# Seven gate and up products of 128 columns per expert slot in place of eight of 112

## The chip, the cores and the metric

The kernel runs on one core of a Trainium2 chip. What counts is the device time of one execution in microseconds (us). The kernel before took 1852.67 us, the median of 3 runs (1850.11 to 1852.83 us). A second execution, recorded by the hardware profiler, gives the trace that is read here.

## The reference, cut to what matters

The program computes three layers on 2048 tokens of width 128: a block with a mixture of experts, a plain attention layer, and the block with the experts once more, each behind a layer norm. All is float32. The change touches the experts alone:

```
probs = softmax(h @ router_w)                  # 8 experts
topv, topi = top_k(probs, 2); topv /= sum(topv)
gate = einsum('bsd,edm->bsem', h, w_gate)      # w_gate [8, 128, 448]
up   = einsum('bsd,edm->bsem', h, w_up)        # w_up   [8, 128, 448]
act  = silu(gate) * up * weights               # only the two chosen experts count
moe  = einsum('bsem,emd->bsd', act, w_down)    # w_down [8, 448, 128]
```

The hidden width is 448, which is 4 times 112 and also 3 times 128 plus 64.

## The kernel before

The program is one loop over the three layers (`nc.Fori(0, NLAYER)`). Each layer has an attention part, whose order of work is written out by a planner (`core_schedule`), and the expert part runs in layers 0 and 2 only. The change leaves the planner and the attention alone.

In the expert part, the 4096 pairs of a token and an expert are sorted by expert into 39 slots (`NSLOT`) of 128 rows, each with one expert. GpSimd gathers the 128 token rows of a slot by an indirect DMA (L1114) and, at the slot's end, scatters 128 result rows (L1127). All engines run a hand-written software pipeline over the slots; the order on each engine is the order of the code, and semaphores tie the engines together.

For slot i, TensorE (PE) does in this order: the transpose of the tile of slot i+1 (`turn`, L1160); the eight gate and up products of slot i (L1179), each with 112 columns of weights held in the array and the 128 tokens moving through it, four into one PSUM bank (gate) and four into the next (up); and the four down products of slot i-1 (L1191), which hold 112 rows by 128 tokens of the activation and add into one PSUM tile. A float32 product of this kind runs as two passes, each with its own weight load (PEld in the trace), so a slot has 1 + 16 + 8 = 25 passes.

ScalarE (ACT) copies the transposed tile (L1202), copies and scales the 896 weight columns of the next slot's expert from `wgu` into the buffer `wcur` (L1209), and takes the silu of the gate bank (L1225). VectorE (DVE) multiplies silu by the up bank into `atb` (L1266, semaphore `act_ready`), works out the row weights (L1254) and scales the finished rows (L1276, semaphore `out_copied`), for which GpSimd's scatter waits. PE's down products wait for `act_ready`, its gate products for the copied weights and tile.

The weights of all experts are loaded once, in layer 0, by four DMAs that SyncE (SP) issues among the attention's own small DMAs: the list `bulk`, one entry each at the events `maxout` 8 to 11 (L549). Those small DMAs (L533, L535) carry the row maxima of a chunk of queries, and the six of L398 load the operands of the next group of heads.

Of the kernel before, what the change touches and what calls it, by code (L numbers as in the profile page):

```python
# [12 lines left out]
T, D = 2048, 128  # L13
# [7 lines left out]
KROWS = 96  # L21
GUARD = 9 * HD
E, M = 8, 448
MC, MR = 4, 112
NLAYER = 3
SCALE = float(1.0 / np.sqrt(np.float32(HD)))
MASKED = -1e30
# [139 lines left out]
def macaron_kernel(nc, x_in, w5, b4, vecs, wo_w, rope, router, w_gate, w_up, w_down, out):  # L167
# [26 lines left out]
    wos = sb("wos", [128, D + 1])  # L194
    rts = sb("rts", [128, E])
    wgu = sb("wgu", [128, E, 2 * M])
    wds = sb("wds", [128, E, MC, D])

    h2 = arena[:, 0:TT * (D + TOPK)].rearrange("p (t d) -> p t d", d=D + TOPK)
    top_w = h2[:, :, D:D + TOPK]  # L200
# [46 lines left out]
    ps = nc.alloc_psum_tensor("ps", [128, 8, CH], F32)  # L247

    pflat = probs[:, :, :, :].rearrange("p a h t -> p (a h t)")
    sgb = [pflat[0:MR, i * CH:(i + 1) * CH] for i in (0, 1)]  # L250
    atb = [pflat[0:MR, i * CH:(i + 1) * CH] for i in (2, 3)]
    wcur = pflat[:, 4 * CH:4 * CH + 4 * M].rearrange("p (b m) -> p b m", b=2)

# [228 lines left out]
    with nc.Fori(0, NLAYER) as layer:  # L483

        with nc.Block() as block:

            @block.sync
            def _(sp):
                one = bass.ds(layer, 1)

                def load_table(c):
                    sp.dma_start(rtab[:, :, c * CH:(c + 1) * CH],
                                 rope[one].rearrange("o p a t -> (o p) a t")[:, :, c * CH:(c + 1) * CH]
                                 ).then_inc(table_loaded[c], 16)

                sp.wait_ge(variance_ready, 1)
                load_table(0)
                load_table(1)
                sp.dma_start(vbc[:, :, :].rearrange("p v d -> p (v d)"),
                             vecs[one].broadcast_to([128, D])).then_inc(vectors_loaded, 16)  # L500
                load_table(2)
                load_table(3)
                sp.dma_start(wos[:, :], wo_w[one].rearrange("o p d -> (o p) d")).then_inc(wo_loaded, 16)

                def load_first(c):
                    for i in (2 * c, 2 * c + 1):
                        sp.wait_ge(parts_stored[i % PB], stored(i))
                    load_operands(sp, 0, slice(c * CH, (c + 1) * CH), chunk_loaded[c])

                for c in range(NC):  # L510
                    cols = slice(c * CH, (c + 1) * CH)
                    sp.wait_ge(part2_ready, 2 * c + 1)
                    sp.dma_start(qsplit[:, :, cols].rearrange("l p t -> p l t"), parts(2 * c)).then_inc(parts_stored[2 * c % PB], 16)
                    sp.wait_ge(part2_ready, 2 * c + 2)
                    sp.dma_start(ksplit[0:3, :, cols].rearrange("l p t -> p l t"),
                                 parts(2 * c + 1)).then_inc(parts_stored[(2 * c + 1) % PB], 16)
                    sp.dma_start(ksplit[3:5, :, cols].rearrange("l p t -> p l t"),
                                 parts(2 * c + 1)[:, 0:2, :]).then_inc(parts_stored[(2 * c + 1) % PB], 16)
                    if c:
                        load_first(c - 1)  # L520

                bulk = [(rts[:, :], router), (wgu[:, :, 0:M], w_gate.rearrange("e d m -> d e m")),
                        (wgu[:, :, M:2 * M], w_up.rearrange("e d m -> d e m")),
                        (wds[0:MR, :, :, :], w_down.rearrange("e (c p) d -> p e c d", p=MR))]
                for ev in events:
                    if ev[0] == "maxout":
                        j = ev[1]
                        g, c = chunks[j]
                        sp.wait_ge(guard_split, j + 1)
                        if j >= MD:  # L530
                            sp.wait_ge(guard_ready[j % MD], 16 * (j // MD))

                        sp.dma_start(guard[j % MD].rearrange("l r t -> r l t"), m3[:, j % MD, :, :]).then_inc(guard_stored[j % MD], 16)  # L533
                        sp.wait_ge(guard_stored[j % MD], 16 * (j // MD + 1))
                        sp.dma_start(qa[GUARD:GUARD + 3, g % 2, :, c * CH:(c + 1) * CH],  # L535
                                     guard[j % MD].rearrange("l (h q) t -> l h (q t)", h=HPG)).then_inc(guard_ready[j % MD], 16)

                        if j == 0:
                            load_first(NC - 1)  # L540
                        elif j == 1:
                            sp.wait_ge(guard_zeroed, 1)
                            load_operands(sp, 1, slice(0, T), group_loaded[1])

                        if BULK <= j < BULK + len(bulk):
                            dst, src = bulk[j - BULK]
                            loaded = weights_loaded if j > BULK else router_loaded
                            with sp.If(layer == 0):
                                sp.dma_start(dst, src).then_inc(loaded, 16)  # L549
                    elif ev[0] == "reload" and ev[1] + 2 < NG:  # L550

                        sp.wait_ge(guard_zeroed, ev[1] + 2)
                        load_operands(sp, ev[1] + 2, slice(0, T), group_loaded[ev[1] + 2])
                sp.wait_ge(weights_scaled, 2)
                sp.dma_start(b4s[:, :], b4[one].rearrange("o p w -> (o p) w")).then_inc(next_loaded, 16)
                sp.wait_ge(output_normalised, len(chunks))
                sp.dma_start(w5s[:, :, :], w5[one].rearrange("o p w d -> (o p) w d")).then_inc(next_loaded, 16)
                sp.wait_ge(next_loaded, 32)
# [377 lines left out]
        with nc.Block() as block:  # L936
# [218 lines left out]
            def _(pe):  # L1155
# [4 lines left out]
                    pe.transpose(ps[:, 7, 0:128], xring[:, u % XR, 0:D], identf[:, :]).then_inc(tile_turned, 1)  # L1160

                with pe.If(layer != 1):
                    pe.wait_ge(weights_loaded, 48)
                    pe.wait_ge(weights_scaled, 2)
                    pe.wait_ge(experts_found, 1)
                    turn(0)
# [1 line left out]
                    for i in range(NSLOT + 1):  # L1168
                        if 1 <= i and i + 1 < NSLOT:
                            turn(i + 1)  # L1170
                        if i < NSLOT:
                            experts.append(pe.value_load(eti[0:1, i:i + 1], min_val=0, max_val=E - 1))
                            pe.wait_ge(expert_copied, i + 1)
                            pe.wait_ge(tile_copied, i + 1)
                            if i >= 2:
                                pe.wait_ge(act_ready, i - 1)
                            for b in (0, 1):
                                for k in range(MC):
                                    ins = pe.matmul(ps[0:MR, 2 * (i % 2) + b, k * 128:(k + 1) * 128],  # L1179
                                                    wcur[:, i % 2, b * M + k * MR:b * M + (k + 1) * MR],  # L1180
                                                    xt[:, i % 2, :], start=True, stop=True)
                                ins.then_inc(gate_up_ready, 1)
                        if i == 0:
                            turn(1)
                        if i >= 1:
                            u = i - 1
                            pe.wait_ge(act_ready, u + 1)
                            if u >= 2:
                                pe.wait_ge(out_copied, u - 1)
                            for k in range(MC):  # L1190
                                ins = pe.matmul(ps[:, 4 + u % 2, 0:D], atb[u % 2][:, k * 128:(k + 1) * 128],  # L1191
                                                wds[0:MR, bass.ds(experts[u], 1), k, :].rearrange("p o d -> p (o d)"),
                                                start=k == 0, stop=k == MC - 1)
                            ins.then_inc(down_ready, 1)

            @block.scalar
            def _(act):
# [6 lines left out]
                with act.If(layer != 1):  # L1204
# [4 lines left out]
                        act.activation(wcur[:, u % 2, :], wgu[:, bass.ds(expert, 1), :].rearrange("p o m -> p (o m)"),  # L1209
                                       ACT.Copy, scale=ln2s[:, 0:1]).then_inc(expert_copied, 1)  # L1210

                    act.wait_ge(weights_loaded, 48)
                    act.wait_ge(experts_found, 1)
                    copy_expert(0)
                    copy_expert(1)
# [2 lines left out]
                    for i in range(NSLOT):  # L1218
# [2 lines left out]
                            copy_expert(i + 1)  # L1221
                        act.wait_ge(gate_up_ready, 2 * i + 1)
                        if i >= 2:
                            act.wait_ge(act_ready, i - 1)
                        act.activation(sgb[i % 2], ps[0:MR, 2 * (i % 2), :], ACT.Silu).then_inc(silu_ready, 1)  # L1225
                        if i == 0:
                            copy_turned(1)

# [14 lines left out]
            def _(dve):  # L1243
                with dve.If(layer != 1):
# [15 lines left out]
                    for i in range(NSLOT + 1):  # L1260
                        if i < NSLOT:
                            dve.wait_ge(silu_ready, i + 1)
                            dve.wait_ge(gate_up_ready, 2 * i + 2)
                            if i >= 2:
                                dve.wait_ge(down_ready, i - 1)
                            dve.tensor_tensor(atb[i % 2], sgb[i % 2], ps[0:MR, 2 * (i % 2) + 1, :],  # L1266
                                              ALU.mult).then_inc(act_ready, 1)
                            if i + 1 < NSLOT:
                                weight(i + 1)
                        if i >= 1:  # L1270
# [99 lines left out]
```

## Time and profile before

| what | value |
|---|---|
| median of 3 runs | 1852.67 us (1850.11 to 1852.83) |
| profiled execution, its own time | 1852.81 us |
| its span, first to last instruction | 1851.2 us |
| PE busy | 1656.6 us, 89% of the span |
| PEld busy | 767.0 us, 41% |
| DVE busy | 1358.2 us, 73% |
| ACT busy | 1135.7 us, 61% |
| POOL (GpSimd) busy | 429.6 us, 23% |
| mean granted PE clock | 0.92 of full |
| first expert part (layer 0) | PE's slots from 540.4 us to 653.7 us |
| second expert part (layer 2) | PE's slots from 1717.9 us on |

The profiled execution lies within the spread of the three runs, 0.14 us over their median. Its own time is 1.6 us more than its span. The rows are in microseconds unless marked ns; an engine's busy share says how long it worked, not whether anything waited for it, and a PE matmul's recorded end is modelled, so that the starts of neighbouring rows tell its pace better than their lengths.

### The profile page before, as it was taken

What the parts mean: (1) busy time and instruction counts of PE and PEld (TensorE: products, weight loads), DVE (VectorE), ACT (ScalarE), POOL (GpSimd) and SP (SyncE); (2) the same over time, 40 slices, a digit from 0 to 9 for tenths busy, and PEclk for the clock granted to TensorE, in tenths of its full rate; (3) what the DMA queues carried; (4) which work ended last, traced back from release to release, by engine and by line L of the source; (5) the groups of instructions that cost most, each with busy time, mean ns of one, the idle gap of its engine ahead of it and who ended that gap; (6) DMA issues with size and microseconds to landing.
All of it is one profiled execution on the core that took longest, in us unless ns stands there. A gap on an engine that the chain in (4) does not pass through costs nothing. (4 is left out here: it accounts for less than half of the span.)

```text
span 1851.2 us, 31726 instructions
## 1 busy us (share of the span) xinstructions
PE 1656.6 (89%) x11226; PEld 767.0 (41%) x11226; DVE 1358.2 (73%) x2852; ACT 1135.7 (61%) x2403; POOL 429.6 (23%) x485
## 2 busy tenths in 40 slices
PE   5899999999949947999999999678999999995895
PEld 3333333333339923333333332333333333332895
DVE  7888999988163348889999983288899999844333
ACT  5355777677836633457777678344567776785464
POOL 6103201101127615031001020150311020200673
PEclk9788999999959967889999999778899999997898
DMA  5400203300011134200202000242002020000113
GB/s 155 115 4 3 53 3 97 77 2 1 9 35 47 46 97 143 53 2 2 53 2 53 2 2 2 60 143 53 2 2 53 2 53 3 2 2 31 38 47 89
DMA packets 49468, 75.72 MB, mean 41 GB/s; under 512 B 9527, under 2 KB 39804, under 8 KB 47736
## 3 DMA queue, kind: packets, MB, share of 16 engines
q1 hardware_dynamic: 43144, 61.94, 12.8%
q0 software_dynamic: 4992, 9.40, 2.1%
q8 instruction: 99, 1.62, 0.4%
q10 hardware_dynamic: 1152, 2.10, 0.3%
q14 instruction: 81, 0.66, 0.1%
HBM read 52.86 MB, written 21.46 MB: 40 GB/s over the span
## 5 line engine op out<-in xcount | busy, mean ns | idle before, releaser
L782 ACT ACTIVATE probs<-ps 128x512 f32<-128x512 f32 (+3 forms) x1920 | 879.0, 543 | 470.0 <-PE ps L915 468.4
L624 DVE TENSOR_REDUCE mpart<-ps 128x1 f32<-128x512 f32 (+3 forms) x1680 | 1015.0, 666 | 114.0 <-PE ps L869 63.1
L869 PE MATMUL ps<-ka,qa 96*128 96x512 bf16 (+3 forms) x1920 | 671.2, 372 | 35.9 <-DMA ka<-ksplit 23.3
L915 PE MATMUL ps<-qa,ka 96*128 96x512 bf16 (+3 forms) x1920 | 616.1, 357 | 1.0 <-DMA qa<-guard 0.3
L928 PE MATMUL ps<-probs,vv 128*9 128x512 f32 (+3 forms) x3840 | 441.9, 532 | 8.8 <-ACT probs L782 8.1
L731 POOL TENSOR_SCALAR_AFFINE_SELECT probs<-probs 128x512 f32<-128x512 f32 x192 | 121.8, 634 | 1166.8 <-ACT probs L782 1166.8
L869 PEld LDWEIGHTS ps<-ka,qa 96*128 96x128 bf16 x1920 | 192.2, 101 | 479.8 <-DVE mpart L624 335.9
L915 PEld LDWEIGHTS ps<-qa,ka 96*128 96x128 bf16 x1920 | 183.7, 100 | 186.5 <-ACT probs L782 69.2
L872 PE MATMUL ps<-mask_rows,identb 128*128 128x128 bf16 x768 | 162.3, 236 | 0.0
L1266 DVE TENSOR_TENSOR probs<-probs,ps 112x512 f32<-112x512 f32 x78 | 53.7, 688 | 144.4 <-ACT probs L1225 126.6
L1179 PE MATMUL ps<-hT,probs 128*112 128x128 f32 x1248 | 155.9, 280 | 1.8 <-ACT hT L1202 1.8
L1179 PEld LDWEIGHTS ps<-hT,probs 128*112 128x112 f32 x1248 | 148.1, 184 | 2.8 <-issue 2.8
L928 PEld LDWEIGHTS ps<-probs,vv 128*9 128x9 f32 x3840 | 57.7, 88 | 157.8 <-ACT probs L782 114.7
L1209 ACT ACTIVATE probs<-wgu,ln2s 128x896 f32 x78 | 81.0, 1042 | 46.1 <-issue 30.6
L1114 POOL DMA_INDIRECT arena<-tokens,from_row x78 | 76.8, 984 | 92.7 <-DVE from_row L1088 69.5
L649 DVE RECIPROCAL rden<-ps 128x16 f32<-128x16 f32 x48 | 12.0, 251 | 112.3 <-PE ps L883 111.9
L872 PEld LDWEIGHTS ps<-mask_rows,identb 128*128 128x128 bf16 x768 | 80.6, 105 | 29.2 <-issue 2.3
L1127 POOL DMA_INDIRECT results<-hT,to_row x78 | 78.5, 1007 | 58.9 <-issue 29.9
L1191 PE MATMUL ps<-wds,probs 112*128 x624 | 82.6, 275 | 0.1
L1191 PEld LDWEIGHTS ps<-wds,probs 112*128 112x128 f32 x624 | 75.9, 192 | 0.4 <-issue 0.4
L1202 ACT ACTIVATE hT<-ps 128x128 f32<-128x128 f32 x78 | 21.6, 277 | 64.9 <-PE ps L1160 64.9
L802 PE MATMUL ps<-identf,onat 128*128 128x128 f32 x48 | 9.1, 321 | 53.5 <-DVE onat L577 53.5
(179 smaller groups left out, 945.5 us busy)
## 6 DMA issues: line engine op xcount, KB each, us to landing
qa<-qsplit SPq DMA_DIRECT2D x27, 384.0 KB
ka<-ksplit SPq DMA_DIRECT2D x27, 384.0 KB
probs<-rope SPq DMA_DIRECT2D x12, 512.0 KB, 6.4
qa<-qsplit SPq DMA_DIRECT2D x36, 96.0 KB
ka<-ksplit SPq DMA_DIRECT2D x36, 96.0 KB
qsplit<-arena SPq DMA_DIRECT2D x6, 384.0 KB, 3.1
ksplit<-arena SPq DMA_DIRECT2D x6, 384.0 KB, 2.9
tokens<-arena SPq DMA_DIRECT2D x2, 1040.0 KB, 3.9
```

What stands on the lines that cost most here:

```text
L624: dve.tensor_reduce(mpart[:, j % MD, h0:h0 + some, qt, kc], ps[:, bank, 0:some * w].rearrange("p (h w) -> p h w", h=some), axis=AX.X, op=A ...
L731: pool.affine_select(out=own, in_=own, compare_op=ALU.is_ge, fill=0.0, base=0, pattern=[[0, HPG], [1, 128]], channel_multiplier=-1).then_i ...
L782: act.activation(probs[:, s % 2, h, 0:n], ps[:, u % SB, 0:n], ACT.Exp, scale=SCALE).then_inc(probs_ready, 1)
L869: ins = pe.matmul(dst, qa[0:KROWS, b, h0 + k, tile * 128:(tile + 1) * 128], ka[0:KROWS, b, h0 + k, kc * CH:kc * CH + n], start=True, stop= ...
L872: ins = pe.matmul(dst[:, n - 128:n], identb[:, :], mask_rows[:, :], start=False, stop=True)
L915: pe.matmul(dst, ka[0:KROWS, b, h, kt * 128:(kt + 1) * 128], qa[0:KROWS, b, h, c * CH + q0:(c + 1) * CH], start=True, stop=True).then_inc( ...
L928: ins = pe.matmul(ps[32 * h:32 * h + HD + 1, SB + MB, q0:CH], vv[:, kt, g * HPG + h, :], probs[:, s % 2, h, 0:CH - q0], start=kt == 0, sto ...
L1114: pool.indirect_dma_start(xring[:, u % XR, :], None, tokens, bass.IndirectOffsetOnAxis(ap=from_row[:, u:u + 1], axis=0)).then_inc(tile_loa ...
L1127: pool.indirect_dma_start(results, bass.IndirectOffsetOnAxis(ap=to_row[:, u:u + 1], axis=0), obuf[:, u % OR, :], None, bounds_check=TOPK * ...
L1179: ins = pe.matmul(ps[0:MR, 2 * (i % 2) + b, k * 128:(k + 1) * 128], wcur[:, i % 2, b * M + k * MR:b * M + (k + 1) * MR], xt[:, i % 2, :], ...
L1191: ins = pe.matmul(ps[:, 4 + u % 2, 0:D], atb[u % 2][:, k * 128:(k + 1) * 128], wds[0:MR, bass.ds(experts[u], 1), k, :].rearrange("p o d -> ...
L1209: act.activation(wcur[:, u % 2, :], wgu[:, bass.ds(expert, 1), :].rearrange("p o m -> p (o m)"), ACT.Copy, scale=ln2s[:, 0:1]).then_inc(ex ...
```

## The change

The gate and up columns of an expert are laid out anew in `wgu`: 384 columns of gate, 384 of up, then the last 64 of gate and the last 64 of up. A slot then has seven products of 128 weight columns: three of gate and one mixed into the gate bank, whose rows 0 to 63 of PSUM are gate and 64 to 127 are up, and three of up into the up bank. `gate_up_ready` is raised after the mixed product and after the last one of up, twice per slot as before.

DVE's product is split: 64 rows by 128 columns, with silu in rows 0 to 63 and up read from PSUM rows 64 to 127, and then 128 rows by 384 columns. Each raises `act_ready`, and all waits for it count in twos.

The down weights lie in `wds` as three blocks of 128 rows and one of 64. There are still four down products per slot; three hold 128 rows, and the fourth 64.
The load list `bulk` has nine entries in place of four, issued as one at event 8 and two each at the events 9 to 12, and the waits for `weights_loaded` count 128 in place of 48.

```diff
-MC, MR = 4, 112
+MC, MR = M // 128, M % 128
+MF = MC * 128
...
-    wds = sb("wds", [128, E, MC, D])
+    wds = sb("wds", [128, E, MC + 1, D])
...
-                bulk = [(rts[:, :], router), (wgu[:, :, 0:M], w_gate.rearrange("e d m -> d e m")),
-                        (wgu[:, :, M:2 * M], w_up.rearrange("e d m -> d e m")),
-                        (wds[0:MR, :, :, :], w_down.rearrange("e (c p) d -> p e c d", p=MR))]
+                gate, up = w_gate.rearrange("e d m -> d e m"), w_up.rearrange("e d m -> d e m")
+                bulk = [(rts[:, :], router),
+                        (wgu[:, :, 0:MF], gate[:, :, 0:MF]),
+                        (wgu[:, :, MF:2 * MF], up[:, :, 0:MF]),
+                        (wgu[:, :, 2 * MF:2 * MF + MR], gate[:, :, MF:M]),
+                        (wgu[:, :, 2 * MF + MR:2 * M], up[:, :, MF:M]),
+                        (wds[0:MR, :, MC, :], w_down[:, MF:M, :].rearrange("e p d -> p e d"))]
+                bulk += [(wds[:, :, k, :], w_down[:, k * 128:(k + 1) * 128, :].rearrange("e p d -> p e d"))
+                         for k in range(MC)]
...
-                                pe.wait_ge(act_ready, i - 1)
-                            for b in (0, 1):
-                                for k in range(MC):
-                                    ins = pe.matmul(ps[0:MR, 2 * (i % 2) + b, k * 128:(k + 1) * 128],
-                                                    wcur[:, i % 2, b * M + k * MR:b * M + (k + 1) * MR],
-                                                    xt[:, i % 2, :], start=True, stop=True)
-                                ins.then_inc(gate_up_ready, 1)
+                                pe.wait_ge(act_ready, 2 * (i - 1))
+                            for k in range(MC):
+                                pe.matmul(ps[:, 2 * (i % 2), k * 128:(k + 1) * 128],
+                                          wcur[:, i % 2, k * 128:(k + 1) * 128], xt[:, i % 2, :],
+                                          start=True, stop=True)
+                            pe.matmul(ps[:, 2 * (i % 2), MF:MF + 128], wcur[:, i % 2, 2 * MF:2 * M],
+                                      xt[:, i % 2, :], start=True, stop=True).then_inc(gate_up_ready, 1)
+                            for k in range(MC):
+                                ins = pe.matmul(ps[:, 2 * (i % 2) + 1, k * 128:(k + 1) * 128],
+                                                wcur[:, i % 2, MF + k * 128:MF + (k + 1) * 128],
+                                                xt[:, i % 2, :], start=True, stop=True)
+                            ins.then_inc(gate_up_ready, 1)
...
-                            for k in range(MC):
-                                ins = pe.matmul(ps[:, 4 + u % 2, 0:D], atb[u % 2][:, k * 128:(k + 1) * 128],
-                                                wds[0:MR, bass.ds(experts[u], 1), k, :].rearrange("p o d -> p (o d)"),
-                                                start=k == 0, stop=k == MC - 1)
+                            for k in range(MC + 1):
+                                rows = slice(0, 128 if k < MC else MR)
+                                ins = pe.matmul(ps[:, 4 + u % 2, 0:D], atb[u % 2][rows, k * 128:(k + 1) * 128],
+                                                wds[rows, bass.ds(experts[u], 1), k, :].rearrange("p o d -> p (o d)"),
+                                                start=k == 0, stop=k == MC)
...
-                            dve.wait_ge(gate_up_ready, 2 * i + 2)
...
-                            dve.tensor_tensor(atb[i % 2], sgb[i % 2], ps[0:MR, 2 * (i % 2) + 1, :],
-                                              ALU.mult).then_inc(act_ready, 1)
+                            dve.tensor_tensor(atb[i % 2][0:MR, MF:CH], sgb[i % 2][0:MR, MF:CH],
+                                              ps[MR:2 * MR, 2 * (i % 2), MF:CH], ALU.mult).then_inc(act_ready, 1)
+                            dve.wait_ge(gate_up_ready, 2 * i + 2)
+                            dve.tensor_tensor(atb[i % 2][:, 0:MF], sgb[i % 2][:, 0:MF],
+                                              ps[:, 2 * (i % 2) + 1, 0:MF], ALU.mult).then_inc(act_ready, 1)
```

On TensorE, in the steady state of the expert part, the order before is this (L1160 is the transpose, the L1172 rows fetch the slot's expert number, L1179 are the gate and up products, L1191 the down products with the address work, ISA, ahead of each):

```order
L1160 MATMUL ps<-identf,arena 128x128 [waits tile_copied,tile_loaded3]
L1172 TENSOR_LOAD eti
L1172 ISA x2
L1179 MATMUL ps<-hT,probs 112x128 [waits act_ready,tile_copied,expert_copied]
L1179 MATMUL ps<-hT,probs 112x128 x7
L1191 ISA [waits act_ready]
L1191 MATMUL ps<-wds,probs 128x128
```

And the same place of the changed kernel, where the lines are L1169, L1181, L1187 to L1193 (gate, mixed, up) and L1206:

```order
L1169 MATMUL ps<-identf,arena 128x128 [waits tile_copied,tile_loaded3]
L1181 TENSOR_LOAD eti
L1181 ISA x2
L1187 MATMUL ps<-hT,probs 128x128 [waits act_ready,tile_copied,expert_copied]
L1187 MATMUL ps<-hT,probs 128x128 x2
L1190 MATMUL ps<-hT,probs 128x128
L1193 MATMUL ps<-hT,probs 128x128 x3
L1206 ISA [waits act_ready]
L1206 MATMUL ps<-wds,probs 128x128
```

One product fewer stands between the transpose and the down products, which stay four and wait for the same things.

On SyncE, in layer 0, the weight loads of the kernel before stand among the small DMAs of the attention like this (from the load of the up weights, event 10, to that of the down weights, event 11):

```order
L549 DMA wgu<-w_up 128x8x448
L548 UNCONDITIONAL_BRANCH
L398 DMA qa<-qsplit 24x8192 [waits guard_zeroed]
L398 DMA ka<-ksplit 24x8192
L398 DMA qa<-qsplit 24x8192
L398 DMA ka<-ksplit 24x8192
L398 DMA qa<-qsplit 24x8192
L398 DMA ka<-ksplit 24x8192
L533 DMA guard<-arena 16x3x128 [waits guard_ready3,guard_split]
L535 DMA qa<-guard 3x4x512 [waits guard_stored3]
L548 COMPARE_AND_BRANCH
L549 DMA wds<-w_down 112x32x128
```

And the same stretch of the changed kernel:

```order
L558 DMA wgu<-w_gate 128x8x64
L558 DMA wgu<-w_up 128x8x64
L556 UNCONDITIONAL_BRANCH
L399 DMA qa<-qsplit 24x8192 [waits guard_zeroed]
L399 DMA ka<-ksplit 24x8192
L399 DMA qa<-qsplit 24x8192
L399 DMA ka<-ksplit 24x8192
L399 DMA qa<-qsplit 24x8192
L399 DMA ka<-ksplit 24x8192
L540 DMA guard<-arena 16x3x128 [waits guard_ready3,guard_split]
L542 DMA qa<-guard 3x4x512 [waits guard_stored3]
L556 COMPARE_AND_BRANCH
```

At event 10 there are now two loads of 64 columns where one of 448 stood; the two loads of 384 columns both stand at event 9, and those of the down weights at the events 11 and 12.

## Rows read from the trace of the kernel before

**Rows 1.** Page, costliest groups: line, engine, operation, count, busy us, mean ns, idle before.

```profile
L1179 PE MATMUL ps<-hT,probs 128*112 128x128 f32 x1248 | 155.9, 280 | 1.8 <-ACT hT L1202 1.8
L1191 PE MATMUL ps<-wds,probs 112*128 x624 | 82.6, 275 | 0.1
```

**Rows 2.** Windows, both expert parts: busy us (instructions) of PE, PEld, DVE, ACT, POOL; clock.

```profile
560.00:640.00 80.00, 80.00 (x730) 80.00 (x729) 29.95 (x117) 52.27 (x87) 57.63 (x59) 1.00 0.19 47
1740.00:1815.00 75.00, 75.00 (x684) 75.00 (x683) 28.12 (x110) 48.93 (x83) 54.17 (x55) 1.00 0.18 47
```

**Rows 3.** Timeline, PE's weight loads, two slots 31 intervals apart: start, length in us.

```profile
553.61 0.14 PEld L1160 LDWEIGHTS ps<-identf,arena 128*128 128x128 f32 x1
...
636.25 1.82 PEld L1179 LDWEIGHTS ps<-hT,probs 128*112 128x112 f32 x16
...
638.00 0.97 PEld L1191 LDWEIGHTS ps<-wds,probs 112*128 112x128 f32 x8
...
638.89 0.14 PEld L1160 LDWEIGHTS ps<-identf,arena 128*128 128x128 f32 x1
```

**Rows 4.** Timeline of one slot, the other engines (idle before, and its releaser).

```profile
631.06 0.28 ACT L1202 ACTIVATE hT<-ps 128x128 f32<-128x128 f32 x1 [0.51 <-PE ps L1160]
...
631.27 0.35 DVE L1276 TENSOR_SCALAR hT<-ps,slot_w 128x128 f32<-128x128 f32 x1
631.81 1.04 ACT L1209 ACTIVATE probs<-wgu,ln2s 128x896 f32 x1 [0.48 <-issue]
...
632.61 1.06 PE L1191 MATMUL ps<-wds,probs 112*128 x8
632.76 0.58 ACT L1225 ACTIVATE probs<-ps 112x512 f32<-112x512 f32 x1
633.37 0.69 DVE L1266 TENSOR_TENSOR probs<-probs,ps 112x512 f32<-112x512 f32 x1 [1.75 <-ACT probs L1225]
```

**Rows 5.** Timeline, PE from the attention's value products (L928) to L900.

```profile
427.12 1.05 PE L928 MATMUL ps<-probs,vv 128*9 128x512 f32 x8
428.09 1.16 PE L900 MATMUL ps<-wos,hT 128*128 128x128 f32 x8
```

**Rows 6.** Timeline, PE from L928 to four transposes (L892).

```profile
444.19 1.05 PE L928 MATMUL ps<-probs,vv 128*9 128x512 f32 x8
445.17 0.66 PE L892 MATMUL ps<-identf,onat 128*128 128x128 f32 x4
```

**Rows 7.** Timeline, PE into L928 and out again.

```profile
421.34 0.38 PE L869 MATMUL ps<-ka,qa 96*128 96x512 bf16 x1
421.65 0.41 PE L928 MATMUL ps<-probs,vv 128*9 128x128 f32 x8
421.99 0.39 PE L869 MATMUL ps<-ka,qa 96*128 96x512 bf16 x1
422.21 0.38 PE L915 MATMUL ps<-qa,ka 96*128 96x512 bf16 x1
```

**Rows 8.** Timeline, POOL at its closest spacing.

```profile
606.57 0.97 POOL L1114 DMA_INDIRECT arena<-tokens,from_row  x1 [0.30 <-PE ps L1160]
...
609.16 0.97 POOL L1114 DMA_INDIRECT arena<-tokens,from_row  x1 [0.30 <-PE ps L1160]
```

**Rows 9.** Timeline of SP's queue: issues of the weight loads and their neighbours.

```profile
281.55 0.40 SPq L549 DMA_DIRECT2D wgu<-w_gate  x1
309.42 0.32 SPq L533 DMA_DIRECT2D guard<-arena  x1
...
319.39 0.31 SPq L398 DMA_DIRECT2D qa<-qsplit  x1
...
362.74 0.71 SPq L535 DMA_DIRECT2D qa<-guard  x1
```

**Rows 10.** DMA issues: count, KB each, median us from issue to landing.

```profile
wgu<-w_up SPq DMA_DIRECT2D x1, 1792.0 KB, 8.9
wds<-w_down SPq DMA_DIRECT2D x1, 1792.0 KB, 8.7
```

More of the change, by code:

```diff
@@ L249, in macaron_kernel @@
     pflat = probs[:, :, :, :].rearrange("p a h t -> p (a h t)")
-    sgb = [pflat[0:MR, i * CH:(i + 1) * CH] for i in (0, 1)]
-    atb = [pflat[0:MR, i * CH:(i + 1) * CH] for i in (2, 3)]
+    sgb = [pflat[:, i * CH:(i + 1) * CH] for i in (0, 1)]
+    atb = [pflat[:, i * CH:(i + 1) * CH] for i in (2, 3)]
     wcur = pflat[:, 4 * CH:4 * CH + 4 * M].rearrange("p (b m) -> p b m", b=2)
@@ L543, in _ @@
                             load_operands(sp, 1, slice(0, T), group_loaded[1])
-                        if BULK <= j < BULK + len(bulk):
-                            dst, src = bulk[j - BULK]
-                            loaded = weights_loaded if j > BULK else router_loaded
+                        if j == BULK:
                             with sp.If(layer == 0):
-                                sp.dma_start(dst, src).then_inc(loaded, 16)
+                                sp.dma_start(*bulk[0]).then_inc(router_loaded, 16)
+                        if BULK < j <= BULK + len(bulk) // 2:
+                            with sp.If(layer == 0):
+                                for dst, src in bulk[2 * (j - BULK) - 1:2 * (j - BULK) + 1]:
+                                    sp.dma_start(dst, src).then_inc(weights_loaded, 16)
                     elif ev[0] == "reload" and ev[1] + 2 < NG:
@@ L1162, in _ @@
                 with pe.If(layer != 1):
-                    pe.wait_ge(weights_loaded, 48)
+                    pe.wait_ge(weights_loaded, 16 * (MC + 5))
                     pe.wait_ge(weights_scaled, 2)
@@ L1186, in _ @@
                             u = i - 1
-                            pe.wait_ge(act_ready, u + 1)
+                            pe.wait_ge(act_ready, 2 * (u + 1))
                             if u >= 2:
                                 pe.wait_ge(out_copied, u - 1)
-                            for k in range(MC):
-                                ins = pe.matmul(ps[:, 4 + u % 2, 0:D], atb[u % 2][:, k * 128:(k + 1) * 128],
-                                                wds[0:MR, bass.ds(experts[u], 1), k, :].rearrange("p o d -> p (o d)"),
-                                                start=k == 0, stop=k == MC - 1)
+                            for k in range(MC + 1):
[3 more added lines that the diff above has]
+                                                start=k == 0, stop=k == MC)
                             ins.then_inc(down_ready, 1)
@@ L1210, in copy_expert @@
                                        ACT.Copy, scale=ln2s[:, 0:1]).then_inc(expert_copied, 1)
-                    act.wait_ge(weights_loaded, 48)
+                    act.wait_ge(weights_loaded, 16 * (MC + 5))
                     act.wait_ge(experts_found, 1)
@@ L1223, in _ @@
                         if i >= 2:
-                            act.wait_ge(act_ready, i - 1)
-                        act.activation(sgb[i % 2], ps[0:MR, 2 * (i % 2), :], ACT.Silu).then_inc(silu_ready, 1)
+                            act.wait_ge(act_ready, 2 * (i - 1))
+                        act.activation(sgb[i % 2], ps[:, 2 * (i % 2), :], ACT.Silu).then_inc(silu_ready, 1)
                         if i == 0:
```

## Prediction

> **What bounds the kernel now.** I read the page's groups first, for the size of the place: the gate and up products are 1248 passes and the down products 624, in 78 slots (39 in each of two layers), with 155.9 and 82.6 us of busy time out of a span of 1851 [rows 1]. Then the windows of the two expert parts: PE is busy for all of 80.00 us and all of 75.00 us, at a granted clock of 1.00, which is 2.4 GHz, while DVE works 37%, ACT 65% and POOL 72% of the time [rows 2]. Then the timeline of PE's weight loads: from the transpose at 553.61 to the one at 638.89 lie 31 slots, 85.28 us, so 2.751 us a slot. In the slot at 636.25 the 16 passes of gate and up take 638.00 - 636.25 = 1.75 us, 0.1094 each, and the 8 of down 0.89 us, 0.1113 each; the transpose fills the remaining 0.11 [rows 3]. These are pace, not length: a pass lasts longer, but the next starts behind it. So PE never waits here and one thing sets the stage, the sum of its 25 passes. What the other engines do is cover.
>
> **The change, part by part.** The sum is made against the profiled execution: 1852.81 us, 1.6 more than its span and 0.14 over the median of the runs, so its shift holds for the median as well.
>
> *Two passes fewer, fourteen wider.* A slot has 14 passes of gate and up in place of 16, each with 128 columns of weights in place of 112. The trace has that pass already: the down products hold 128 columns and keep a pace of 0.1113 us, against 0.1094 for 112 [rows 3]. So 14 x 0.1113 = 1.558 replaces 1.75, a gain of 0.192 us a slot. If the pace were not touched by the width it would be 14 x 0.1094, a gain of 0.218; these are the ends. I take the down products' pace, as they have the same width.
>
> *The fourth down product.* The number of down products stays, but the last of a slot now holds 64 rows and is addressed to half of the array. No such product stands in the trace. The nearest are the attention's value products (L928), each addressed to a quarter of the array's columns, between products on the whole array. From L869, which ends at 421.34 + 0.38 = 421.72, to the first of the two passes of L928, which ends 0.11 before 421.65 + 0.41 = 422.06, lie 0.23 us, where neighbours on the whole array end 0.11 apart for that width: 0.12 lost on the way in. On the way out L869 ends at 421.99 + 0.39 = 422.38, 0.32 after L928, and the L915 behind it follows at a distance of 0.22: 0.10 lost [rows 7]. That is what the switch costs where the load of the new weights is short (9 columns) or quick (bf16). It costs more where float32 weights of 128 columns come next, since their load can no longer hide behind the product before. L928 to L900, two passes each: L928 ends at 428.17, the eight passes of L900 at 429.25 and so the first at 429.25 - 7 x 0.111 = 428.47, which is 0.30 later where 0.11 is the pace: 0.19 lost [rows 5]. L928 to the transposes L892: end 445.24, first end 445.83 - 3 x 0.11 = 445.50, 0.26 later: 0.15 lost [rows 6].
>
> In the new slot the way in leads to a float32 product of 128 columns in two passes, which is L900's case, 0.19; the way out leads to the next slot's transpose, which is L892's case, 0.15. Together 0.34 us a slot. The bounds: nothing, if half the rows need no switch; 0.22 by rows 7, if only the emptying counts and the loads still hide; 0.45, if in addition the second pass of the 64-row product must wait for its own load (0.10 more, the difference between a switch before L900 and one before L928). A switch could not gain anything, since the pass itself is as long as before. I take 0.34: by kind of load it is what stands in the trace, and only the direction of the cut, rows in place of columns, is not.
>
> By the Trainium skill, TensorEngine Tiling (Array Packing), Key Properties, a change of the tiling mode empties the array, while a change of tile within one mode does not. Rows 5 to 7 agree with it for a cut by columns, with 0.10 to 0.19 us each time; no row here shows a cut by rows, for which the page would have the same.
>
> *Sum.* A slot goes from 2.751 to 2.751 - 0.192 + 0.34 = 2.90 us. 78 x 0.148 = 11.5 us; the last slot of each part has no transpose behind its down products, which takes off 2 x 0.15. So +11.2 us, and 1852.8 becomes 1864.0.
>
> *DVE's product in two.* L1266 takes 0.69 for 512 columns and L1276 0.35 for 128 [rows 4], hence about 0.0009 us per column above a fixed part; 384 columns are 0.58 and 128 are 0.35, at most 0.24 more than now, and not less than now, as the columns are the same. DVE idles 1.75 us before it. What waits behind is the slot's down products: L1266 ends at 634.06, and PE's next down products start one slot after 632.61, at 635.36 [rows 4], so 1.3 us of cover; it costs nothing, nor would it in a slot of 2.56. Were the cover gone it would be 0.24 a slot, 19 us. ACT's work is the same three instructions of the same free size: from 631.06 to 633.34, 2.28 us a slot [rows 4], less than any period considered here. POOL at its closest needs 609.16 - 606.57 = 2.59 us a slot for two DMAs [rows 8], less than 2.90.
>
> *The weight loads.* SP now issues two loads at 281.55 where it issued one, and behind them the small DMA of 309.42 [rows 9]; a load of 1792 KB lands in 8.9 us [rows 10], so two of 1536 KB, at most 18 us in a row, are done by 300. At event 10 the two loads of 64 columns are 2048 pieces of 256 bytes; the down weights of now are 3584 pieces of 512 bytes in 8.7 us [rows 10], so these take at most that, and the operand loads at 319.39 [rows 9] stand behind no more than before. The last two loads follow the small DMA at 362.74 [rows 9] and are needed when the expert part begins, 160 us later. Nothing waits; the bounds are a few us either way, if an operand load lands later or earlier.
>
> **The rivals.**
>
> *No switch (faster).* If the array runs 64 rows like 112, without emptying, the place is the same, its price falls to nothing, and the gain of 0.192 stands: 78 x 0.192 = 15.0, and 1837.8 us. The point from which it decides: the switch must cost less than 0.192 a slot for a gain. For it speaks that the products on 96 rows of the attention (L869) and on 112 rows flow without a gap; against it that these are addressed to the whole array, and that each row of L928 shows the loss. POOL would then be 0.03 short per slot (2.59 against 2.56), about 1 us in 33 slots, which the eight tile buffers hold.
>
> *Emptying alone.* If the loads still hide, the switch costs 0.22 and the slot 2.78: +2.2, about 1855; with 0.10 each way it is +0.6. Rows 5 and 6 speak against it.
>
> *The loads pace the products.* If the pace of gate and up went by the weight columns, 14 x 128 = 16 x 112 and the gain would be gone: 1852.8 + 78 x 0.34 = 1879. The down products contradict it: 14% more columns cost 2% of pace [rows 3].
> The Trainium skill, TensorE: Matmul & The Clock Gate, LDWEIGHTS (loading the stationary operand), has the load's time go by its columns and not its rows; the trace shows only that in this stretch the pace does not go with it.
>
> *The second pass waits too.* Switch 0.45, slot 3.01, +20: 1873.
>
> **How the numbers follow.** The forecast, a switch of 0.27 to 0.40, has 0.65 and its own range is 1858 to 1869; emptying alone or a part of the load (up to 0.27) has 0.16, between 1852 and 1858; no switch, or one worth little, 0.14, at 1838 to 1849; the two dearer cases 0.05. The predicted time is the first's, 1864. The range from 1846 to 1870 leaves out most of the no-switch case and the two dearer ones, under 0.2 together. What a measurement of this kernel can tell from no change is about 0.2%, 3.7 us: below 1849 lies the no-switch case, 0.14, and I add 0.01 for odds elsewhere; within lies half and more of the middle case, 0.10; above lies the rest, 0.75.
>
> **What would show it.** In the changed profile PE's weight loads of gate and up should stand 1.56 us before those of down, a slot should be 2.90 us, and within it the last two passes of down should begin 0.2 us late, and the transpose some 0.15 late, with idle time on PEld there that no engine ends. Weight loads of the 64-row product that follow at 0.111 like the others would make the prediction wrong, and the slot would be 2.56. A slot of 3.0 would mean the second pass; waits of PE for DVE, ACT or the tile gathers would mean that cover I counted on is gone.

## The result, and the profile after

The changed kernel takes 1865.89 us, the median of 8 runs (1862.38 to 1867.37); the kernel before, beside it, 1852.62 us (1850.03 to 1855.72, 8 runs). The ratio is 1.0071, with a 95% interval of 1.0059 to 1.0082: 13 us slower, where 11.2 were forecast. The profiled execution took 1864.69 us, its span is 1863.0, and that is 11.8 us over the span before.

The windows of the two expert parts, with the columns of [rows 2], come first:

```profile
560.00:640.00 80.00, 80.00 (x637) 73.51 (x635) 32.06 (x136) 50.00 (x83) 54.41 (x56) 1.00 0.17 44
1740.00:1815.00 75.00, 75.00 (x595) 68.87 (x596) 30.86 (x130) 46.30 (x78) 50.94 (x53) 1.00 0.17 44
```

PE is still busy all the time at a granted clock of 1.00, so neither PE's own column nor its clock tells that anything is lost. Two other things do. PE runs 637 passes in 80 us where it ran 730; and the weight loads, 80.00 of 80.00 before, now have 6.49 us in which none runs. ACT and POOL are less busy than they were, DVE is a little busier (32.06 us for 29.95), and the profile shows PE waiting for none of them. The page's groups of the down products say the same. The first row is the loads before, whose products took 82.6 us [rows 1]; the other two are the changed kernel's products and loads:

```profile
L1191 PEld LDWEIGHTS ps<-wds,probs 112*128 112x128 f32 x624 | 75.9, 192 | 0.4 <-issue 0.4
```
```profile
L1206 PE MATMUL ps<-wds,probs 128*128 (+1 forms) x624 | 97.7, 288 | 0.0
L1206 PEld LDWEIGHTS ps<-wds,probs 128*128 128x128 f32 (+1 forms) x624 | 81.9, 191 | 9.6
```

The loads now have 9.6 us of idle time, 0.12 a slot, with no releaser behind it: nobody that the profile knows is being waited for. The timeline of PE's weight loads gives the length of a slot by two transposes 30 slots apart (start and length in us):

```profile
556.20 0.14 PEld L1169 LDWEIGHTS ps<-identf,arena 128*128 128x128 f32 x1
...
643.45 0.14 PEld L1169 LDWEIGHTS ps<-identf,arena 128*128 128x128 f32 x1
```

That is 87.25 / 30 = 2.908 us, against 2.751 [rows 3]; the forecast was 2.90. One slot on PE shows where it goes:

```profile
631.82 0.33 PE L1169 MATMUL ps<-identf,arena 128*128 128x128 f32 x1
631.99 0.83 PE L1187 MATMUL ps<-hT,probs 128*128 128x128 f32 x6
632.66 0.39 PE L1190 MATMUL ps<-hT,probs 128*128 128x128 f32 x2
632.88 0.83 PE L1193 MATMUL ps<-hT,probs 128*128 128x128 f32 x6
633.55 1.25 PE L1206 MATMUL ps<-wds,probs 128*128 x8
634.73 0.33 PE L1169 MATMUL ps<-identf,arena 128*128 128x128 f32 x1
634.90 0.83 PE L1187 MATMUL ps<-hT,probs 128*128 128x128 f32 x6
```

The 14 passes of gate and up start at 631.99 and those of down at 633.55: 1.56 us in place of 1.75. (By the weight loads, which the prediction named for this sign, it is 1.61, from 631.83 to 633.44: the first load of gate now starts together with the late transpose's own.) The eight passes of down now take 1.25 us where they took 1.06 [rows 4], 0.19 more. They end at 634.80 and the transpose ends at 635.06, 0.26 later where neighbours on the whole array end 0.11 apart: 0.15 more. The weight loads of the down products here and one slot on, and the answer for the stretch from 634.25 on alone, put the first loss at the 64-row product:

```profile
633.44 1.17 PEld L1206 LDWEIGHTS ps<-wds,probs 128*128 128x128 f32 x8
...
636.35 1.17 PEld L1206 LDWEIGHTS ps<-wds,probs 128*128 128x128 f32 x8
```
```profile
634.31 0.30 PEld L1206 LDWEIGHTS ps<-wds,probs 64*128 64x128 f32 x2
634.73 0.14 PEld L1169 LDWEIGHTS ps<-identf,arena 128*128 128x128 f32 x1
```

The eight loads begin at 633.44, and at a pace of 0.111 the seventh would start at 634.11. It starts at 634.31. The 64-row product's own second load follows without another gap, since the two end 0.30 after the first began, 0.11 for the pace and 0.19 for a load.

VectorE's two products, in the timeline of DVE:

```profile
634.39 0.29 DVE L1280 TENSOR_TENSOR probs<-probs,ps 64x128 f32<-64x128 f32 x1 [1.69 <-ACT probs L1240]
634.71 0.56 DVE L1283 TENSOR_TENSOR probs<-probs,ps 128x384 f32<-128x384 f32 x1
```

From the start of the first to the end of the second are 0.88 us, where one product took 0.69 [rows 4]. The hidden values are there at 635.27, and the loads of the down products that need them start at 636.35: 1.08 us of cover.

The budget of the two profiles: the 34 even slots of each part, from the fifth transpose on, are 34 x 0.157 = 5.3 us longer, 10.7 in all. The first part begins 2.45 us later; the last experiment below puts this down to scatter between executions. The first three slots of the second part are shorter instead, 1734.49 - 1726.25 = 8.24 us where they took 10.44, with a mean granted clock of 0.77 in place of 0.54, where 0.50 is the level of 1.2 GHz and 1.00 that of 2.4 (the windows of these slots, before and after; the clock stands behind the busy times):

```profile
1717.80:1728.30 10.50, 9.12 (x42) 8.25 (x43) 1.50 (x6) 3.07 (x6) 4.88 (x6) 0.54 0.16 38
```
```profile
1726.20:1734.50 8.30, 6.80 (x40) 5.96 (x41) 2.02 (x10) 3.01 (x6) 4.80 (x6) 0.77 0.22 48
```

That is no sign of the new layout either: the kernel with the last product cut, below, has the old layout and takes 8.63 us for these slots (1733.10 to 1741.73). 10.7 + 2.45 - 2.2 leave 0.85 of the 11.8 us, spread over the remaining slots and the stretches around the parts.

### The profile page after: what moved, and what is told of

It reads as the page before. It is cut to its first block and busy times, and to the rows that moved or that the text cites. A ratio compares the mean times of both kernels' runs of the same rounds, so it can differ in the third digit from the quotient of the medians.

```text
span 1863.0 us, 31496 instructions
## 1 busy us (share of the span) xinstructions
PE 1668.2 (90%) x11070; PEld 758.3 (41%) x11070; DVE 1370.2 (74%) x2930; ACT 1135.5 (61%) x2403; POOL 429.6 (23%) x485
## 5 line engine op out<-in xcount | busy, mean ns | idle before, releaser
L1280 DVE TENSOR_TENSOR probs<-probs,ps 64x128 f32<-64x128 f32 x78 | 22.6, 290 | 137.3 <-ACT probs L1240 137.3
L1206 PE MATMUL ps<-wds,probs 128*128 (+1 forms) x624 | 97.7, 288 | 0.0
L1206 PEld LDWEIGHTS ps<-wds,probs 128*128 128x128 f32 (+1 forms) x624 | 81.9, 191 | 9.6
L1187 PE MATMUL ps<-hT,probs 128*128 128x128 f32 x468 | 67.7, 282 | 1.9 <-ACT hT L1217 1.9
L1193 PE MATMUL ps<-hT,probs 128*128 128x128 f32 x468 | 66.8, 280 | 0.0
L1187 PEld LDWEIGHTS ps<-hT,probs 128*128 128x128 f32 x468 | 64.3, 206 | 3.1 <-issue 2.9
```

Source lines behind the costliest of these rows:

```text
L1187: pe.matmul(ps[:, 2 * (i % 2), k * 128:(k + 1) * 128], wcur[:, i % 2, k * 128:(k + 1) * 128], xt[:, i % 2, :], start=True, stop=True)
L1193: ins = pe.matmul(ps[:, 2 * (i % 2) + 1, k * 128:(k + 1) * 128], wcur[:, i % 2, MF + k * 128:MF + (k + 1) * 128], xt[:, i % 2, :], start=T ...
L1206: ins = pe.matmul(ps[:, 4 + u % 2, 0:D], atb[u % 2][rows, k * 128:(k + 1) * 128], wds[rows, bass.ds(experts[u], 1), k, :].rearrange("p o d ...
```

## The experiments

Theory 1 is the prediction's: the seven products gain 0.19 us a slot, and the passage of the array from whole to half and back costs 0.195 and 0.145. The rivals: the rest of the new layout costs it (theory 2), short products as such (theory 3), the end of the slot alone (theory 4), each half-array product by itself (theory 5). The chips differ a little, so times of different experiments are compared by their ratio to the kernel before on the same chip.

### The fourth product on the whole array

```diff
+ pool.memset(wds[MR:KR, :, MC, :], 0.0)            # once, at the program's start; KR = 128
+ for b in (0, 1):                                  # once in each expert part
+     dve.memset(atb[b][MR:KR, MF:CH], 0.0).then_inc(pads_zeroed, 1)
- rows = slice(0, 128 if k < MC else MR)
+ rows = slice(0, 128 if k < MC else KR)
```

(the semaphore of the first memset and the waits for both are left out here)

> The seven products stay; the fourth down product gets 128 rows, so it is addressed to the whole array. Its rows 64 to 127 are zeros on both sides: the weights' once at the start of the program (GpSimd), the hidden values' once in each expert part (VectorE, two small memsets). Theory 1 (the loss is the passage into and out of the half-array product, 0.195 and 0.145 us a slot, and the seven products do gain 0.192): the slot falls from 2.908 to 2.56 us, or to 2.59 if GpSimd's own 2.59 a slot is then the bound; 78 slots give 1837 to 1841 us, 12 to 15 under the kernel before. Theory 2 (the loss lies in the rest of the new layout: the product cut in two on VectorE, the wider weight loads, the order in which the banks come free): the slot stays near 2.9 and the time near 1865.

Measured: 1841.13 us (4 runs) against 1855.05 us for the kernel before, a ratio of 0.9923 (0.9907 to 0.9940). Its first window, two transposes 30 slots apart, and one slot on PE:

```profile
560.00:640.00 80.00, 80.00 (x719) 80.00 (x719) 36.77 (x155) 56.37 (x95) 60.62 (x62) 1.00 0.21 50
```
```profile
555.68 0.14 PEld L1173 LDWEIGHTS ps<-identf,arena 128*128 128x128 f32 x1
...
632.66 0.14 PEld L1173 LDWEIGHTS ps<-identf,arena 128*128 128x128 f32 x1
```
```profile
601.08 1.06 PE L1212 MATMUL ps<-wds,probs 128*128 x8
601.98 0.27 PE L1173 MATMUL ps<-identf,arena 128*128 128x128 f32 x1
602.09 0.83 PE L1191 MATMUL ps<-hT,probs 128*128 128x128 f32 x6
```

The slot is 76.98 / 30 = 2.566 us. The loads have no idle time left, the eight passes of down are back at 1.06, and the transpose ends at 602.25, 0.11 after them. All of the loss is gone, with the seven products, VectorE's two products, the wider loads and the order of the banks left as they are: theory 2 falls. What remains of the change is its gain, 2.751 - 2.566 = 0.185 us a slot. This kernel is also faster than the kernel before and the changed one.

### The same with 72 rows

```diff
- KR = 128
+ KR = 72
```

> As the kernel with 128 rows, but with 8 rows of zeros only: the fourth down product has 72 rows, and the smallest part of the array that holds 72 rows is all of it. Theory 1 (what counts is the part of the array that the product is addressed to): slot 2.56 to 2.59, time that of the 128-row kernel within 0.2%, 1837 to 1841 us. Theory 3 (what counts is that the product is short, fewer rows than its neighbours): 72 rows are nearer to 64 than to 128, so most of the loss stays, slot 2.85 to 2.90, 1860 to 1865 us.

Measured: 1841.15 us (4 runs), ratio 0.9918 (0.9897 to 0.9938).

```profile
554.86 0.14 PEld L1173 LDWEIGHTS ps<-identf,arena 128*128 128x128 f32 x1
...
631.89 0.14 PEld L1173 LDWEIGHTS ps<-identf,arena 128*128 128x128 f32 x1
```

77.03 / 30 = 2.568 us. Eight more rows take away the whole loss, so it does not go by the number of rows: theory 3 falls.
### The cut alone, in the kernel before

```diff
+ rows = slice(0, 64 if k in (3,) else MR)
- ins = pe.matmul(ps[:, 4 + u % 2, 0:D], atb[u % 2][:, k * 128:(k + 1) * 128],
-                 wds[0:MR, ...], start=k == 0, stop=k == MC - 1)
+ ins = pe.matmul(ps[:, 4 + u % 2, 0:D], atb[u % 2][rows, k * 128:(k + 1) * 128],
+                 wds[rows, ...], start=k == 0, stop=k == MC - 1)
```

> The kernel before, with eight products of 112, and only its last down product cut from 112 rows to 64 (48 of the 448 hidden units are left out of the output). Nothing else is changed. Theory 1: 2.751 + 0.195 + 0.145 = 3.09 us a slot, 78 x 0.34 = 26.5 us more, about 1879 us. Theory 2 (the loss lies in the rest of the new layout, which is absent here): 2.75 and 1852 to 1853 us.

Measured: 1881.14 us (4 runs), ratio 1.0144 (1.0126 to 1.0161). Two transposes 30 slots apart, then PE in one slot:

```profile
556.90 0.14 PEld L1160 LDWEIGHTS ps<-identf,arena 128*128 128x128 f32 x1
...
649.65 0.14 PEld L1160 LDWEIGHTS ps<-identf,arena 128*128 128x128 f32 x1
```
```profile
602.10 1.25 PE L1192 MATMUL ps<-wds,probs 112*128 x8
603.27 0.33 PE L1160 MATMUL ps<-identf,arena 128*128 128x128 f32 x1
```

92.75 / 30 = 3.092 us: 0.341 more, from a product with less work in it and nothing else touched. The down products take 1.25 us in place of 1.06, and the transpose ends at 603.60, 0.25 after their end at 603.35, so 0.14 more. The price is the same without the new layout.

### All four products cut

```diff
- rows = slice(0, 64 if k in (3,) else MR)
+ rows = slice(0, 64 if k in (0, 1, 2, 3) else MR)
```

> The kernel before with all four down products cut from 112 rows to 64 (192 of the 448 hidden units are left out). Theory 1 (the cost belongs to the passage between full and half array, one in and one out a slot, however many half-array products stand between): 2.751 + 0.195 + 0.145 = 3.09 us a slot, as with one product cut, about 1880 us. Theory 5 (each half-array product costs 0.34 by itself, as a slower product): 2.751 + 4 x 0.34 = 4.11 us a slot, about 1958 us.

Measured: 1880.67 us (4 runs), ratio 1.0127 (1.0104 to 1.0149).

```profile
559.28 0.14 PEld L1160 LDWEIGHTS ps<-identf,arena 128*128 128x128 f32 x1
...
652.03 0.14 PEld L1160 LDWEIGHTS ps<-identf,arena 128*128 128x128 f32 x1
```
```profile
602.73 1.91 PE L1179 MATMUL ps<-hT,probs 128*112 128x128 f32 x16
604.57 1.16 PE L1192 MATMUL ps<-wds,probs 64*128 x8
605.66 0.33 PE L1160 MATMUL ps<-identf,arena 128*128 128x128 f32 x1
```
```profile
604.57 0.96 PEld L1192 LDWEIGHTS ps<-wds,probs 64*128 64x128 f32 x8
```

92.75 / 30 = 3.092 us again: four half-array products in a row cost what one costs, and theory 5 falls. The rows show the parts. Gate and up end at 604.64 and the eight passes at 605.73, 1.09 later where 8 x 0.1115 = 0.89: 0.20 on the way in. The transpose ends at 605.99, 0.26 later: 0.15 on the way out. Between them a half-array pass runs at the usual pace: the eight loads take 0.96 us, against 0.97 [rows 3].

The Trainium skill, TensorEngine Tiling (Array Packing), Key Properties, says that a change of the tiling mode drains the array and that a change of tile within a mode does not. These two runs agree with the first half for a cut by rows, in that in and out cost 0.34 us; all four products stand on the same tile, so the second half is not shown by them. What the array does meanwhile is not in the trace.

### The 64-row product first

```diff
- for k in range(MC + 1):
+ for k in (MC, 0, 1, 2):
```

(with `start` and `stop` at the first and the last of them)

> The changed kernel with the 64-row product first among the four down products in place of last. Theory 1: in behind the last up product 0.195 us, out into the two-pass load of the next down product some 0.19 (the way in is measured there; out into such a load is not) in place of 0.145 into the transpose; slot 2.93 to 2.96 against 2.908, 1866 to 1869 us. Theory 4 (only the way out to the transpose and the wait at the slot's end cost, and the entry is an accident of being last): 0.145 goes, slot 2.72 to 2.77, 1850 to 1855 us. If the place is indifferent: 2.91, 1865.

Measured: 1869.95 us (4 runs), ratio 1.0081 (1.0063 to 1.0099). Two transposes 30 slots apart, then PE around the down products, the first pass of them by itself in the second answer:

```profile
556.13 0.15 PEld L1169 LDWEIGHTS ps<-identf,arena 128*128 128x128 f32 x1
...
644.71 0.14 PEld L1169 LDWEIGHTS ps<-identf,arena 128*128 128x128 f32 x1
```
```profile
602.09 0.28 PE L1193 MATMUL ps<-hT,probs 128*128 128x128 f32 x1
602.29 0.37 PE L1206 MATMUL ps<-wds,probs 64*128 x1
```
```profile
602.29 1.35 PE L1206 MATMUL ps<-wds,probs 64*128 x8
603.48 0.27 PE L1169 MATMUL ps<-identf,arena 128*128 128x128 f32 x1
```

88.58 / 30 = 2.953 us. The last pass of up ends at 602.37 and the first of the 64-row product at 602.66: 0.29 in place of 0.11, so 0.18 to 0.20 on the way in. The other seven passes need 0.98 us, where 7 x 0.1115 is 0.78: 0.20 on the way out, now into the two-pass load of the next down product. The transpose ends 0.11 after the down products and loses nothing. So theory 4 falls: the loss goes with the product, not with the end of the slot. Over the kernel with 128 rows the passage costs 2.953 - 2.566 = 0.387 us here and 2.908 - 2.566 = 0.342 in the changed kernel; the way out, 0.20 into a two-pass load here and 0.15 into the transpose there, makes the difference of 0.045.

### More work on VectorE

```diff
+ for r in range(3):
+     dve.wait_ge(dcopy_done, 3 * i + r)
+     dve.tensor_tensor(dcopy[:, r, :], sgb[i % 2][0:MR, MF:CH],
+                       ps[MR:2 * MR, 2 * (i % 2), MF:CH], ALU.mult).then_inc(dcopy_done, 1)
  dve.tensor_tensor(atb[i % 2][0:MR, MF:CH], ...)
```

> The changed kernel with three more products of 64 x 128 on VectorE in each slot, ahead of its small one (written to a tile of their own that nobody reads), so that the hidden values are ready some 3 x 0.29 = 0.87 us later. Theory 1 (VectorE's share of the change costs nothing, since TensorE comes to the down products over 1 us after the hidden values are there): slot 2.91 and 1865 us as before the edit, within 0.2%. Theory 2 (VectorE's part stands on the path): a good part of 0.87 comes through, slot 3.3 to 3.8, 1895 to 1930 us.

Measured: 1867.64 us (5 runs), ratio 1.0059 (1.0040 to 1.0077), against 1.0071 without the edit. DVE in one slot, and the loads of the down products that follow:

```profile
601.35 0.94 DVE L1284 TENSOR_TENSOR dcopy<-probs,ps 64x128 f32<-64x128 f32 x3 [0.83 <-ACT probs L1242]
602.21 0.28 DVE L1286 TENSOR_TENSOR probs<-probs,ps 64x128 f32<-64x128 f32 x1
602.52 0.56 DVE L1289 TENSOR_TENSOR probs<-probs,ps 128x384 f32<-128x384 f32 x1
...
603.31 1.17 PEld L1208 LDWEIGHTS ps<-wds,probs 128*128 128x128 f32 x8
```

The extra work moves the end of the last product by 0.86 us (602.21 - 601.35), to 603.08, still 0.23 before the loads; the slot is 2.908 us in the middle of the part. Four of the later slots in the two parts are longer, of which this is one (two transposes):

```profile
607.50 0.14 PEld L1171 LDWEIGHTS ps<-identf,arena 128*128 128x128 f32 x1
...
610.61 0.14 PEld L1171 LDWEIGHTS ps<-identf,arena 128*128 128x128 f32 x1
```

It takes 3.11 us. Its hidden values are ready at 609.19, 1.69 after the first of the two transposes where 1.40 is usual, and its loads start at 609.33, 0.2 later than at the usual pace. So with the cover nearly used up, a late slot does come through, about 0.8 us in the four slots together. The 0.19 us by which VectorE's two products are longer than the one are far inside the 1.08 us of cover and cost nothing.

### Nine loads in the kernel before

```diff
- bulk = [(rts[:, :], router), (wgu[:, :, 0:M], gate), (wgu[:, :, M:2 * M], up), (wds[0:MR], down)]
+ bulk = [router; gate 0:384; up 0:384; gate 384:448; up 384:448; down blocks 3, 0, 1, 2]
```

(written short here; issued as in the changed kernel: the router at event 8, then two at each of the next four)

> The kernel before with the weights fetched as in the changed one: the router and then eight smaller transfers, two an event, in place of three, into the old layout of eight products of 112. Theory 1 (the order and the size of these transfers cost nothing): within 0.2% of the kernel before, 1851 to 1856 us, slot 2.751. If the 2.45 us by which the first expert part began later in the changed kernel's profile come from the transfers: 1855 to 1858 us, and the first part begins near 543 rather than 540.4.

Measured: 1854.91 us (10 runs) against 1854.66 (14 runs), ratio 0.9994 (0.9982 to 1.0006). The transpose that opens the first expert part, here, in the changed kernel, and in the kernel with the last product cut, whose loads are those of before:

```profile
540.73 0.18 PEld L1167 LDWEIGHTS ps<-identf,arena 128*128 128x128 f32 x1 [4.60 <-issue]
```
```profile
542.89 0.18 PEld L1169 LDWEIGHTS ps<-identf,arena 128*128 128x128 f32 x1 [4.58 <-issue]
```
```profile
542.99 0.18 PEld L1160 LDWEIGHTS ps<-identf,arena 128*128 128x128 f32 x1 [4.59 <-issue]
```

With the new loads the part begins as early as before (540.4), and with the old ones it can begin as late as in the changed kernel, or later still (545.38 in the kernel with all four products cut). The loads cost nothing that these runs can tell, and the 2.45 us lie within a scatter of the attention part between executions. What makes it scatter was not tried.

## Why the prediction was right

**What bounds the kernel.** PE's passes set the stage: in the changed kernel the slot grew while VectorE had 1.08 us of cover, and with 0.86 of it used up all but four of the 78 slots stayed as they were. In the kernel with 128 rows PE's loads run without a gap at 2.566 us a slot.

**Two passes fewer.** 0.192 us a slot was the term; the runs without the passage give 0.185. The pace of the down products was the right one to take for a load of 128 columns, as the fourteen passes in 1.56 us show; the rival in which the loads pace the products (no gain at all) is excluded: it had 1879 us.

**The passage.** 0.19 in and 0.15 out were read from two places of the attention, where the cut is by columns. Cut by rows it costs 0.20 and 0.15, in both layouts. Taking the neighbour by the kind of load that follows (L900 for the way in, L892 for the way out, [rows 5, 6]) and not the quick loads of [rows 7] is what carried the size: with 0.22 the forecast would have been 1855. The kernel with the 64-row product first confirms this choice from another side, since its way out leads into a load like that of L900 and costs 0.20. The dearer rival, with the second pass waiting too, is excluded by the 64-row product's two loads standing 0.11 apart. Its price was also mis-added: the difference between a switch before L900 and one before L928 is 0.19 - 0.12 = 0.07 by the prediction's own readings, and not 0.10, which puts that rival at 0.41 and about 1870 us.

At every place that was read the loss is about as long as the load that follows: 0.20 for loads of 0.19 us (L1206, and L900 with 0.19), 0.15 for the transposes' 0.14, 0.10 for L869's 0.10, 0.12 for L928's 0.09. That fits the prediction's reason, a load that can no longer hide behind the product before. It is argued from these lengths and not shown, as no run changed the load alone.

**The sum.** A slot of 2.908 against 2.90 forecast; +13 us by the ratio and +11.8 in the profiles against +11.2. The interval of the ratio, 10.9 to 15.2 us, holds the forecast. The gain that is 0.007 smaller makes 0.5 us of the difference; the rest is within what two executions differ by. That the two profiles come within 0.6 us of the forecast is in part luck: the 2.45 us of the later start and the 2.2 us of the shorter first slots, of which the sum has neither, happen to cancel.

**Costed at nothing.** VectorE has room for 0.86 us more than the second product in all but four slots, and the weight loads, tried alone, are worth between -3.3 and +1.1 us by their interval. That covers the point that was only bounded, a few us either way for a late operand load. POOL, at 54 of 80 us, became less busy than before.

**The rival on the other side.** It was said that without the passage the kernel would take 1837.8 us. That kernel could be made: its ratio of 0.9923 on 1852.67 gives 1838.4. POOL is 0.03 us short in such a slot, as the prediction said. Its gathers in that kernel, 29 slots apart:

```profile
561.75 0.97 POOL L1127 DMA_INDIRECT arena<-tokens,from_row  x1 [0.30 <-issue]
...
637.01 0.97 POOL L1127 DMA_INDIRECT arena<-tokens,from_row  x1 [0.30 <-issue]
```

That is 75.26 / 29 = 2.595 us, against PE's 2.566. The lead of a gather over the transpose of its tile shrinks with it, from 6.76 us (568.51) to 5.97 for the last one of the part (642.98), and the tile buffers hold this: the last tile lands 3.5 us after its gather began, well ahead of its transpose. So POOL does not bound this kernel.

## What to carry to other kernels

Before a product is cut to 64 rows between neighbours on the whole array, look for what such a passage costs elsewhere in the same trace, and take the place where the next load is of the same kind; here 0.34 us a slot outweighed two whole passes. If the cut is wanted for another reason, pad the rows with zeros until the product needs the whole array (72 were enough here), or put all products on the same half side by side, since one passage served four of them. A busy share of 100% on PE does not exclude such a loss: count passes per window, and look for idle time of the weight loads that has no releaser.

## What the runs showed of the hardware that was not expected

A float32 product of 72 rows and one of 128 take the same time in this place (slots of 2.568 and 2.566 us), and one of 64 rows takes 0.34 us more for the slot. So the step lies between 64 and 72 rows; fewer than 64 were not tried. Products on the same half run at the same 0.11 us a pass as whole ones, so half the rows bring nothing in time there. Two halves at work at once were not tried.
